# Layer 0 attention: two probability chains added on VectorE, one sum on TensorE, and the output bank copied by ScalarE

## The chip, the cores and the metric

The kernel runs on the eight cores of one Trainium2 chip. Each core has TensorE (matmuls), VectorE, ScalarE, GpSimd and SyncE, which each work through a queue of their own in order, and the DMA queues. Four batches of 512 latent rows are split so that each core computes 256 rows of one batch; the cores do not exchange data. The metric is the device time of the slowest core in microseconds.

## The reference

Two cross-attention layers follow each other. The change lies in the first, which attends from 512 latents to 1601 context rows and the 512 latents themselves (2113 keys), with 16 heads of 32:

```python
h = jnp.concatenate([x, latents], axis=1)
q = (latents @ q_w + q_b).reshape(b, k_len, NH, DH)
kv = (h @ kv_w + kv_b).reshape(b, p + k_len, NH, DH, 2)
kmat, v = (kv[..., 0], kv[..., 1])
attn = jnp.einsum('bkhd,bnhd->bhkn', q, kmat) / DH
attn = jnp.where(full_mask[:, None, None, :], attn, -jnp.inf)
attn = jax.nn.softmax(attn.astype(jnp.float32), axis=-1).astype(q.dtype)
attn_out = jnp.einsum('bhkn,bnhd->bkhd', attn, v).reshape(b, k_len, H)
```

An output projection, a normalisation and a two-layer perceptron follow, and then the second attention layer with its own norm.

## The kernel before

Layer 0 works head by head on transposed scores: keys on the partitions (17 tiles of 128), the core's 256 latents along the free axis. A head takes five steps of up to four key tiles. `attention_plan` writes one list of items for all engines, and each engine's program walks through that list and takes the items that concern it, in that order. The letters are:

- A: a maximum round. TensorE multiplies 128 latents by a chunk of 424 (or 418) keys into one bank of `psR`, and VectorE reduces it to a maximum (line 693). Ten rounds per head, two heads ahead of use. N, H, G and L are VectorE's small reductions that finish a head's maxima.
- M: TensorE turns the maxima into rows (line 814), ScalarE copies them.
- B: the scores of a step into two banks of `psB` (line 829); P: ScalarE's exponential into `pt` (line 637), and for the short fifth step into `last_probabilities`.
- W: probabilities times values into the bank `psO`, with 32 output columns per matmul (line 844).
- Chains: GpSimd adds the probabilities of steps 0 and 1 into one chain, those of steps 2, 3 and 4 into another (lines 543 and 547).
- S and T: TensorE sums the two chains over the partitions with a matrix of ones, S starts the accumulation in one bank of `psR` and T ends it (lines 854 and 863); ScalarE copies the sums out (line 618).
- E: VectorE copies `psO` to `osb` (line 724), so that the next head's W can start.
- Y, R, X: every four heads, the sums are spread (line 870), VectorE takes two reciprocals (line 729), and the outputs are put together (lines 878 and 884) and multiplied (line 735).
- Q and J are projections for later heads and for layer 1, each read by ScalarE and split by VectorE (line 679).

`psR` has three banks (`NR = 3`), shared by Q, K, J, A, M, S and T (one place for both), Y and X in the order of the list: an item takes the bank of the item three places earlier and waits until that one has been read:

```python
if ring[item] > NR:
    last = in_ring[ring[item] - NR - 1]
    pe.wait_ge({"Q": s_split, "K": s_split, "J": s_split, "A": s_red, "M": s_rows, ...
```

The rounds A of a head are dealt out over the five steps. In a step the list holds B, half of the step's A, P, W where it is due, S, T and E at a head's end (two steps behind its last B), the other half of the A, and then what was put off to this step. M stands at the end of the third step. GpSimd has four chain buffers, so two heads' worth: a chain may be overwritten once T of two heads earlier is done.

Of the kernel before, what the change touches and what calls it, by code (L numbers as in the profile page):

```python
# [41 lines left out]
D = 512  # L42
# [107 lines left out]
def attention_plan(heads, chunks, pairs, per_group, prologue, extra, exp_lag, pv_lag, sums):  # L150

    plan = list(prologue)
    steps = [(h, p) for h in range(heads) for p in range(pairs)]
    queue, later = [], {}
    for i in range(len(steps) + pv_lag + 11):
        if i < len(steps):
            h, p = steps[i]
            if p == 0 and h + 2 < heads:
                queue = [("A", h + 2, qt, c) for qt in range(QT) for c in range(chunks)] + [("N", h + 2)]
            plan.append(("B", h, p))  # L160
            share = -(-len(queue) // (pairs - p))
            plan += queue[:share // 2]
            plan += extra.get((h, p), [])
        if 0 <= i - exp_lag < len(steps):
            plan.append(("P", *steps[i - exp_lag]))
        if 0 <= i - pv_lag < len(steps):
            h, p = steps[i - pv_lag]
            if p < pairs - 1 and p % 2:
                plan += [("W", h, p - 1), ("W", h, p)]
            if p == pairs - 1:  # L170
                if sums:
                    plan += [("S", h), ("T", h)]
                plan.append(("E", h))
                if h % per_group == per_group - 1:
                    g = h // per_group
                    later.setdefault(i + 2 + sums, []).append(("Y", g))
                    for n in range(QT):
                        later.setdefault(i + 3 + sums + n, []).append(("R", g, n))
                    later.setdefault(i + 3 + QT + sums, []).append(("X", g))
        if i < len(steps):  # L180
            plan += queue[share // 2:share]
            queue = queue[share:]
        plan += later.pop(i, [])
        plan += extra.get(i - len(steps), [])
        if i < len(steps) and steps[i][1] == pairs // 2 and steps[i][0] + 1 < heads:
            plan.append(("M", steps[i][0] + 1))
    assert not later

    out, open_steps = [], []
    for item in plan:  # L190
        out.append(item)
        if item[0] in ("A", "B") and open_steps:
            out.append(open_steps.pop(0))
        elif item[0] == "N":
            assert not open_steps
            open_steps = [("H", item[1]), ("G", item[1]), ("L", item[1])]
    assert not open_steps
    return out
# [161 lines left out]
def layer0_attention(nc, ctx, ios, keep, sem):  # L360
# [57 lines left out]
    s_rs, s_att = sem("l0_rsum"), sem("l0_att")  # L418
    s_rows, s_zero = sem("l0_max_rows"), sem("l0_zeros")
    s_padd, s_sum = sem("l0_chained"), sem("l0_sums")  # L420
    s_tot, s_mg = sem("l0_sums_copied"), sem("l0_max_plus_hi")

    ring = order(plan, "Q", "K", "J", "A", "M", "S", "Y", "X")
    in_ring = [x for x in plan if x in ring]
    m_uses = order(plan, "Q", "K", "J", "M", "T", "Y", "X")
    kq = order(plan, "Q", "K", "J")
# [123 lines left out]
    def _(act):  # L550
# [13 lines left out]
        for item in plan:  # L564
# [44 lines left out]
            elif item[0] == "M":  # L609
                psM = psR[:, ring[item] % NR, :]  # L610
                act.wait_ge(s_m, m_uses[item])
                act.activation(qst[96:98, item[1] % SLOTS, :], psM[96:98, 0:L], ACT.Copy).then_inc(s_rows, 1)  # L612

            elif item[0] == "T":
                h = item[1]
                psM = psR[:, ring[("S", h)] % NR, :]
                act.wait_ge(s_m, m_uses[item])
                act.activation(totals(h), psM[:, 0:L], ACT.Copy).then_inc(s_tot, 1)

            elif item[0] == "Y":  # L620
                psM = psR[:, ring[item] % NR, :]
                act.wait_ge(s_m, m_uses[item])
                if item[1]:
                    act.wait_ge(s_att, item[1])
                else:
                    act.wait_ge(s_vout, T0)
                act.activation(rsum[:, :], psM[:, 0:L], ACT.Copy).then_inc(s_sum, 1)

            elif item[0] == "P":
                _, h, p = item  # L630
                n, full = bb[("B", h, p)], FULL0 * h + p
                act.wait_ge(s_b, n)
                if p < FULL0:
                    if full >= NPT0:
                        act.wait_ge(s_pv, full - NPT0 + 1)
                        act.wait_ge(s_padd, adds_through(*divmod(full - NPT0, FULL0)))
                    act.activation(pt[:, full % NPT0, :], score_banks(n), ACT.Exp, scale=1.0 / D0).then_inc(s_exp, 1)  # L637
                else:
                    r = rows(T0 - 1, N0)
                    if h >= NLAST0:  # L640
                        act.wait_ge(s_m, m_uses[("X", (h - NLAST0) // 4)])
                        act.wait_ge(s_padd, ADDS * (h - NLAST0 + 1))
                    act.activation(plast[0:r, h % NLAST0, :], score_banks(n)[0:r, 0:L], ACT.Exp, scale=1.0 / D0).then_inc(s_exp, 1)

    @block.vector
    def _(dve):
        dve.memset(ones[:, :], 1.0).then_inc(s_ones, 1)
        for item in plan:
# [67 lines left out]
                with nc.allow_low_precision(reason="an exact difference of two numbers, rounded once"):  # L716
                    dve.tensor_reduce(mz[:, h % 2, :, 97], nmax[:, h % 2, :, :], AX.X, ALU.add).then_inc(s_ml, 1)

            elif item[0] == "E":
                h = item[1]  # L720
                dve.wait_ge(s_pv, FULL0 * (h + 1))
                if h >= NOSB0:
                    dve.wait_ge(s_m, m_uses[("X", (h - NOSB0) // 4)])
                dve.tensor_copy(osb[:, h % NOSB0, :], psO[:, 0:L]).then_inc(s_osb, 1)

            elif item[0] == "R":
                _, g, i = item
# [10 lines left out]
    def _(pe):  # L738
        for item in plan:
            k = item[0]  # L740
            if item in ring:
                psM = psR[:, ring[item] % NR, :]
                if ring[item] > NR:
                    last = in_ring[ring[item] - NR - 1]
                    pe.wait_ge({"Q": s_split, "K": s_split, "J": s_split, "A": s_red, "M": s_rows, "S": s_tot, "Y": s_sum, "X": s_att}[last[0]],
                               kq[last] if last in kq else aa[last] if last in aa else last[1] + 1)
            if item in to_dram:

# [97 lines left out]
                                   start=(p == 0), stop=(p == FULL0 - 1), skip_group_check=True)  # L846
                mm.then_inc(s_pv, 1)

            elif k == "S":
                h = item[1]  # L850
                c = chains[len(CHAINS) * h % NCH]
                pe.wait_ge(s_padd, adds_through(h, CHAINS[0][-1]))
                for q in range(TPS):
                    pe.matmul(psM[32 * q:32 * q + 32, 0:L], ones[:, :], c[:, L * q:L * q + L],
                              start=True, stop=False, skip_group_check=True)

            elif k == "T":
                h = item[1]
                psM = psR[:, ring[("S", h)] % NR, :]
                pe.wait_ge(s_padd, ADDS * (h + 1))  # L860
                c = chains[(len(CHAINS) * h + 1) % NCH]
                for q in range(TPS):
                    mm = pe.matmul(psM[32 * q:32 * q + 32, 0:L], ones[:, :], c[:, L * q:L * q + L],
                                   start=False, stop=True, skip_group_check=True)
                mm.then_inc(s_m, 1)

            elif k == "Y":
# [820 lines left out]
```

## Time and profile before

| | us |
|---|---|
| median of three runs | 601.85 |
| lowest, highest | 601.03, 603.55 |
| the profiled execution | 601.39 |
| its span, slowest core | 599.5 |
| spans of all cores | 587.7 to 599.5 |
| TensorE, VectorE, ScalarE, GpSimd busy | 549.3, 385.8, 299.7, 229.8 |

The span runs from the first to the last instruction of a core; the execution's time has some 2 us around it. Busy times are averages over stages with different limits: the loop over heads in layer 0 runs from about 130 to 284 us of the span, the middle to about 370, layer 1 behind it. In the rows further down, a line of a timeline gives the start, the duration, the engine, the line of the code, the operation with what it writes and reads, how many instructions were merged, and in brackets how long the engine was idle before and what ended that.

### The profile page before, as it was taken

What the parts mean: (1) busy time and instruction counts of PE and PEld (TensorE: products, weight loads), DVE (VectorE), ACT (ScalarE), POOL (GpSimd) and SP (SyncE); (2) the same over time, 40 slices, a digit from 0 to 9 for tenths busy, and PEclk for the clock granted to TensorE, in tenths of its full rate; (3) what the DMA queues carried; (4) which work ended last, traced back from release to release, by engine and by line L of the source; (5) the groups of instructions that cost most, each with busy time, mean ns of one, the idle gap of its engine ahead of it and who ended that gap; (6) DMA issues with size and microseconds to landing.
All of it is one profiled execution on the core that took longest, in us unless ns stands there. A gap on an engine that the chain in (4) does not pass through costs nothing. (4 is left out here: it accounts for less than half of the span.)

```text
span 599.5 us, 10013 instructions; the slowest of 8 cores (587.7 to 599.5 us)
## 1 busy us (share of the span) xinstructions
PE 549.3 (92%) x3568; PEld 346.3 (58%) x3568; DVE 385.8 (64%) x1029; ACT 299.7 (50%) x398; POOL 229.8 (38%) x132
## 2 busy tenths in 40 slices
PE   2699999988999999999489998999999999999993
PEld 1588788975665656554278877554444444444330
DVE  0554235455778777713269872978889889889545
ACT  0422121234656656662023322178897888888750
POOL 0211121015556657581000013294665465646201
PEclk9999999989999999999899999579999999999998
DMA  8922178213434534303765644733141240300000
GB/s 216 269 108 83 42 177 214 76 47 88 103 92 106 123 82 114 95 2 106 139 233 173 208 170 58 181 48 36 22 55 22 36 50 7 43 0 2 1 0 35
DMA packets 28062, 54.85 MB, mean 91 GB/s; under 512 B 5629, under 2 KB 17854, under 8 KB 26094
## 3 DMA queue, kind: packets, MB, share of 16 engines
q1 hardware_dynamic: 20238, 47.06, 33.5%
q10 hardware_dynamic: 7776, 7.17, 3.8%
q8 instruction: 28, 0.46, 0.3%
q14 instruction: 20, 0.16, 0.1%
HBM read 35.33 MB, written 7.02 MB: 71 GB/s over the span
## 5 line engine op out<-in xcount | busy, mean ns | idle before, releaser
L1408 DVE CUSTOM_DVE_ANT_0 tile_b<-l_psR,maskN 128x400 f32<-128x400 f32 (+1 forms) x256 | 133.3, 570 | 26.9 <-PE l_psR L1489 26.4
L1337 POOL TENSOR_TENSOR l_pt<-l_pt,l_maskT 128x1024 f32<-128x1024 f32 (+1 forms) x42 | 100.1, 2392 | 64.2 <-ACT l_pt L1363 64.2
L693 DVE TENSOR_REDUCE l_acc<-l_psR 128x1 f32<-128x424 f32 (+1 forms) x160 | 90.7, 590 | 29.0 <-PE l_psR L804 27.7
L637 ACT ACTIVATE l_pt<-l_psB 128x1024 f32<-128x1024 f32 x64 | 65.3, 1024 | 35.8 <-PE l_psB L829 35.3
L1489 PE MATMUL l_psR<-split_w,qst 64*128 64x400 f32 (+1 forms) x256 | 74.1, 462 | 2.8 <-DVE l_acc L1408 0.8
L1378 ACT ACTIVATE l_pt<-l_pt 128x1024 f32<-128x1024 f32 x64 | 67.3, 1057 | 13.1 <-DVE l_pt L1434 6.7
L1489 PEld LDWEIGHTS l_psR<-split_w,qst 64*128 64x128 f32 x256 | 35.4, 197 | 60.8 <-DVE l_acc L1408 46.3
L1535 PE MATMUL l_psO<-l_pt,V 128*32 128x512 f32 (+1 forms) x416 | 59.4, 604 | 0.8 <-ACT l_pt L1372 0.4
L804 PE MATMUL l_psR<-l_kst,l_qst 128*128 128x424 f32 (+1 forms) x160 | 57.4, 397 | 2.8 <-issue 2.3
L792 PE MATMUL l_psB<-l_wvs,l_tok 128*128 128x512 f32 (+1 forms) x204 | 52.1, 410 | 4.5 <-DVE l_wvs L653 4.5
L543 POOL TENSOR_TENSOR l_chains<-l_pt 128x1024 f32<-128x1024 f32 x16 | 38.0, 2378 | 41.6 <-ACT l_pt L637 40.9
L526 POOL TENSOR_TENSOR l_tok<-hT,l_tok 128x1024 fp32r<-128x1024 f32 (+1 forms) x9 | 18.2, 2025 | 90.7 <-ACT l_tok L607 90.7
L1517 PE MATMUL l_psB<-qst,split_w 64*128 64x512 f32 (+1 forms) x208 | 50.9, 426 | 0.3 <-ACT qst L1356 0.3
L592 ACT ACTIVATE tile_c<-l_psR,consts 128x256 fp32r<-128x256 f32 (+1 forms) x27 | 12.3, 457 | 77.2 <-PE l_psR L755 73.9
L829 PE MATMUL l_psB<-l_qst,l_kst 128*128 128x256 f32 (+1 forms) x272 | 48.1, 294 | 2.2 <-ACT l_qst L612 1.5
L543 POOL TENSOR_TENSOR tile_c<-l_pt 128x1024 f32<-128x1024 f32 x16 | 39.0, 2438 | 27.2 <-ACT l_pt L637 27.2
L1521 PE MATMUL l_psB<-l_maskP,identR 128*128 128x512 f32 x160 | 48.8, 427 | 0.0
L792 PEld LDWEIGHTS l_psB<-l_wvs,l_tok 128*128 128x128 f32 (+1 forms) x204 | 39.1, 193 | 15.5 <-POOL l_tok L526 5.7
L1372 ACT ACTIVATE l_pt<-l_psB 128x1024 f32<-128x1024 f32 x40 | 40.9, 1022 | 12.8 <-PE l_psB L1521 12.4
L829 PEld LDWEIGHTS l_psB<-l_qst,l_kst 128*128 128x128 f32 (+1 forms) x272 | 40.8, 192 | 6.6 <-issue 3.8
L1363 ACT ACTIVATE l_pt<-l_psB 128x1024 f32<-128x1024 f32 (+1 forms) x42 | 42.8, 1018 | 1.4 <-PE l_psB L1517 1.2
L804 PEld LDWEIGHTS l_psR<-l_kst,l_qst 128*128 128x128 f32 x160 | 28.8, 194 | 22.1 <-DVE l_acc L693 11.2
(146 smaller groups left out, 815.9 us busy)
## 6 DMA issues: line engine op xcount, KB each, us to landing
l_kst<-l_later_keys SPq DMA_DIRECT2D x36, 264.1 KB, 4.2
mid_w<-in_w SPq DMA_DIRECT2D x32, 256.0 KB, 4.5
l_later_keys<-tile_c ACTq DMA_DIRECT2D x24, 256.0 KB, 3.1
split_w<-proj SPq DMA_DIRECT2D x48, 100.1 KB, 3.7
l_kst<-proj SPq DMA_DIRECT2D x12, 264.1 KB, 3.9
l_qst<-proj SPq DMA_DIRECT2D x64, 32.0 KB, 2.2
tile_c<-in_wo SPq DMA_DIRECT2D x2, 1024.0 KB, 7.3
maskN<-in_maskN SPq DMA_DIRECT2D x2, 800.5 KB, 6.7
```

The lines of the kernel that those rows point to most:

```text
L543: pool.tensor_tensor(into, pt[:, (full - 1) % NPT0, :], pt[:, full % NPT0, :], ALU.add).then_inc(s_padd, 1)
L637: act.activation(pt[:, full % NPT0, :], score_banks(n), ACT.Exp, scale=1.0 / D0).then_inc(s_exp, 1)
L693: dve.tensor_reduce(acc[:, h % 2, qt, c:c + 1], psR[:, ring[item] % NR, 0:w], AX.X, ALU.max).then_inc(s_red, 1)
L792: mm = pe.matmul(psB[0:r, t % 4, :], tok[:, t // 2 % 2, a, ko, t % 2 * P:t % 2 * P + r], wvs[:, c, ko, :], start=(ko == 0 and a == c), sto ...
L804: pe.matmul(psM[:, 0:CH0[c + 1] - CH0[c]], qst[:, s, qt * P:(qt + 1) * P], kst[:, s, CH0[c]:CH0[c + 1]], start=True, stop=True).then_inc(s ...
L829: mm = pe.matmul(score_banks(n)[0:r, at:at + L], kst[:, s, kt * P:kt * P + r], qst[:, s, :], start=True, stop=True)
L1337: pool.tensor_tensor(probabilities(n, r), probabilities(n, r), mask_of(t, r), ALU.add).then_inc(s_padd, 1)
L1378: act.activation(probabilities(n, r), probabilities(n, r), ACT.Exp).then_inc(s_exp, 1)
L1408: dve.tensor_tensor_reduce(junk[:, n % 2, 0:hi - lo], bank(at)[:, 0:hi - lo], maskN[:, qt % QT, lo:hi], 1.0, -3e38, ALU.add, ALU.max, acc[ ...
L1489: pe.matmul(bank(item)[:, 0:CH1[c + 1] - CH1[c]], qst[half, s, qt * P:(qt + 1) * P], kst[half, p % KSLOTS, CH1[c]:CH1[c + 1]], start=True, ...
L1517: mm = pe.matmul(psB[0:r, 2 * (n % 2) + e, :], kst[half, p % KSLOTS, t * P:t * P + r], qst[half, s, :], start=True, stop=item not in by_pe ...
L1535: mm = pe.matmul(psO[32 * q:32 * q + 32, :], V1[0:r, x, kv, :], pt[0:r, n % NPT1, 512 * e:512 * e + 512], start=(x < 2), stop=(x >= T1 - 2 ...
```

## The change

For each head a new item D on VectorE adds the first chain into the second. S goes; T alone sums the joined chain, starts and ends its accumulation, and has a ring place of its own. E is done by ScalarE and stands ahead of D. T comes two steps behind D, and Y, R and X of a group two steps later than before.

```diff
             if p == pairs - 1:
-                if sums:
-                    plan += [("S", h), ("T", h)]
-                plan.append(("E", h))
+                plan += [("E", h), ("D", h)]
+                later.setdefault(i + 2, []).append(("T", h))
                 if h % per_group == per_group - 1:
                     g = h // per_group
-                    later.setdefault(i + 2 + sums, []).append(("Y", g))
+                    later.setdefault(i + 4 + sums, []).append(("Y", g))
                     for n in range(QT):
-                        later.setdefault(i + 3 + sums + n, []).append(("R", g, n))
-                    later.setdefault(i + 3 + QT + sums, []).append(("X", g))
+                        later.setdefault(i + 5 + sums + n, []).append(("R", g, n))
+                    later.setdefault(i + 5 + QT + sums, []).append(("X", g))
...
-    ring = order(plan, "Q", "K", "J", "A", "M", "S", "Y", "X")
+    ring = order(plan, "Q", "K", "J", "A", "M", "T", "Y", "X")
...
+            elif item[0] == "E":
+                h = item[1]
+                act.wait_ge(s_pv, FULL0 * (h + 1))
+                if h >= NOSB0:
+                    act.wait_ge(s_m, m_uses[("X", (h - NOSB0) // 4)])
+                act.activation(osb[:, h % NOSB0, :], psO[:, 0:L], ACT.Copy).then_inc(s_osb, 1)
...
-            elif item[0] == "E":
+            elif item[0] == "D":
                 h = item[1]
-                dve.wait_ge(s_pv, FULL0 * (h + 1))
-                if h >= NOSB0:
-                    dve.wait_ge(s_m, m_uses[("X", (h - NOSB0) // 4)])
-                dve.tensor_copy(osb[:, h % NOSB0, :], psO[:, 0:L]).then_inc(s_osb, 1)
+                first, second = (chains[(len(CHAINS) * h + i) % NCH] for i in range(2))
+                dve.wait_ge(s_padd, ADDS * (h + 1))
+                dve.tensor_tensor(second, first, second, ALU.add).then_inc(s_one, 1)
...
-            elif k == "S":
-                h = item[1]
-                c = chains[len(CHAINS) * h % NCH]
-                pe.wait_ge(s_padd, adds_through(h, CHAINS[0][-1]))
-                for q in range(TPS):
-                    pe.matmul(psM[32 * q:32 * q + 32, 0:L], ones[:, :], c[:, L * q:L * q + L],
-                              start=True, stop=False, skip_group_check=True)
-
             elif k == "T":
                 h = item[1]
-                psM = psR[:, ring[("S", h)] % NR, :]
-                pe.wait_ge(s_padd, ADDS * (h + 1))
+                pe.wait_ge(s_one, h + 1)
                 c = chains[(len(CHAINS) * h + 1) % NCH]
                 for q in range(TPS):
                     mm = pe.matmul(psM[32 * q:32 * q + 32, 0:L], ones[:, :], c[:, L * q:L * q + L],
-                                   start=False, stop=True, skip_group_check=True)
+                                   start=True, stop=True, skip_group_check=True)
                 mm.then_inc(s_m, 1)
```

In the changed file the lines of the engines' programs have moved by six or so: A's matmul is line 810, M's 820, B's 835, W's 850, T's 860, the reduction 700, the small reduction L 724, D 730.

TensorE, one head, before, from the second W of a head to M:

```order
L844 MATMUL l_psO<-l_pt,l_V 32x256 x8
L804 MATMUL l_psR<-l_kst,l_qst 128x424 x2
L829 MATMUL l_psB<-l_qst,l_kst 128x256 x4
L804 MATMUL l_psR<-l_kst,l_qst 128x424
L854 MATMUL l_psR<-tile_c,l_ones 32x256 x4
L863 MATMUL l_psR<-tile_c,l_ones 32x256 x4
L804 MATMUL l_psR<-l_kst,l_qst 128x418
L829 MATMUL l_psB<-l_qst,l_kst 128x256 x4
L804 MATMUL l_psR<-l_kst,l_qst 128x424 x2
L814 MATMUL l_psR<-identR,l_mz 98x128 x2
```

And after, from the first W of a head, where T (line 860) now is, to the A of 418 columns (B, two A and M follow as above):

```order
L850 MATMUL l_psO<-l_pt,l_V 32x256 x8
L810 MATMUL l_psR<-l_kst,l_qst 128x424
L860 MATMUL l_psR<-l_chains,l_ones 32x256 x4
L835 MATMUL l_psB<-l_qst,l_kst 65x256
L810 MATMUL l_psR<-l_kst,l_qst 128x418
L835 MATMUL l_psB<-l_qst,l_kst 128x256 x4
L810 MATMUL l_psR<-l_kst,l_qst 128x424
L850 MATMUL l_psO<-l_pt,l_V 32x256 x8
L810 MATMUL l_psR<-l_kst,l_qst 128x424 x2
L835 MATMUL l_psB<-l_qst,l_kst 128x256 x4
L810 MATMUL l_psR<-l_kst,l_qst 128x424
L810 MATMUL l_psR<-l_kst,l_qst 128x418
```

The two A on either side of the sums are neighbours now; T stands between an A and the short B of the same head's fifth step.

VectorE, one head, before (L717 is L, the last of the small reductions):

```order
L717 TENSOR_REDUCE l_mz<-l_nmax 128x2
L693 TENSOR_REDUCE l_acc<-l_psR 128x1 x2
L724 COPY l_osb<-l_psO 128x256
L693 TENSOR_REDUCE l_acc<-l_psR 128x1 x6
L700 TENSOR_REDUCE l_nmax<-l_acc 128x2
```

And after:

```order
L724 TENSOR_REDUCE l_mz<-l_nmax 128x2
L700 TENSOR_REDUCE l_acc<-l_psR 128x1 x2
L730 TENSOR_TENSOR tile_c<-tile_c 128x1024
L700 TENSOR_REDUCE l_acc<-l_psR 128x1 x6
L707 TENSOR_REDUCE l_nmax<-l_acc 128x2
```

D stands where the copy stood, ahead of the reduction of the 418-column A.

VectorE at the end of layer 0, before (line 679 splits the projections J, 729 is the reciprocal, 735 the last multiply):

```order
L724 COPY l_osb<-l_psO 128x256
L679 SCALAR_TENSOR_TENSOR proj<-l_psR,consts,proj 128x400 x2
L729 RECIPROCAL proj<-proj 128x128 x2
L679 SCALAR_TENSOR_TENSOR proj<-l_psR,consts,proj 128x401
L735 TENSOR_TENSOR attnT<-l_psR,proj 128x256
```

And after:

```order
L730 TENSOR_TENSOR tile_c<-tile_c 128x1024
L686 SCALAR_TENSOR_TENSOR proj<-l_psR,consts,proj 128x400 x2
L686 SCALAR_TENSOR_TENSOR proj<-l_psR,consts,proj 128x401
L735 RECIPROCAL proj<-proj 128x128 x2
L741 TENSOR_TENSOR attnT<-l_psR,proj 128x256
```

The two reciprocals have moved behind the last split.

## Rows read from the trace of the kernel before

**Rows 1.** Busy us by stage: TensorE, loads, VectorE, ScalarE, GpSimd, clock, DMA share, GB/s.

```profile
153.00:284.00 131.00, 127.29 (x1192) 78.78 (x1188) 85.43 (x197) 75.36 (x106) 77.59 (x42) 1.00 0.36 90
```

**Rows 2.** Timeline, TensorE: starts of M (line 814), seven of fourteen.

```profile
142.41 0.37 PE L814 MATMUL l_psR<-identR,l_mz 128*98 128x128 f32 x2
...
154.16 0.37 PE L814 MATMUL l_psR<-identR,l_mz 128*98 128x128 f32 x2
...
170.17 0.38 PE L814 MATMUL l_psR<-identR,l_mz 128*98 128x128 f32 x2
...
190.04 0.37 PE L814 MATMUL l_psR<-identR,l_mz 128*98 128x128 f32 x2
...
234.13 0.38 PE L814 MATMUL l_psR<-identR,l_mz 128*98 128x128 f32 x2
...
241.94 0.38 PE L814 MATMUL l_psR<-identR,l_mz 128*98 128x128 f32 x2
...
259.21 0.31 PE L814 MATMUL l_psR<-identR,l_mz 128*98 128x128 f32 x2
```

**Rows 3.** Timeline of all engines, the end of one plain head.

```profile
239.08 0.74 POOL L547 TENSOR_TENSOR tile_c<-tile_c,l_last_probabilities 65x256 f32<-65x256 f32 x1
...
239.63 1.09 DVE L693 TENSOR_REDUCE l_acc<-l_psR 128x1 f32<-128x424 f32 x2
239.71 1.02 ACT L637 ACTIVATE l_pt<-l_psB 128x1024 f32<-128x1024 f32 x1 [1.23 <-PE l_psB L829]
239.79 0.64 PE L854 MATMUL l_psR<-tile_c,l_ones 128*32 128x256 f32 x8
...
240.25 0.61 PE L863 MATMUL l_psR<-tile_c,l_ones 128*32 128x256 f32 x8
240.64 0.41 DVE L724 COPY l_osb<-l_psO 128x256 f32<-128x256 f32 x1
240.79 0.46 PE L804 MATMUL l_psR<-l_kst,l_qst 128*128 128x418 f32 x1
240.81 2.39 POOL L543 TENSOR_TENSOR l_chains<-l_pt 128x1024 f32<-128x1024 f32 x1 [0.98 <-ACT l_pt L637]
240.93 0.38 ACT L618 ACTIVATE tile_b<-l_psR 128x256 f32<-128x256 f32 x1 [0.20 <-PE l_psR L863]
...
241.29 1.26 DVE L693 TENSOR_REDUCE l_acc<-l_psR 128x1 f32<-128x417 f32 x2 [0.24 <-PE l_psR L804]
...
241.56 0.55 PE L804 MATMUL l_psR<-l_kst,l_qst 128*128 128x424 f32 x2
```

**Rows 4.** Groups by line and shape, VectorE: count, then busy us, mean ns.

```profile
L1434 DVE TENSOR_TENSOR l_pt<-l_psB,l_maskT 128x1024 f32<-128x1024 f32 x13 | 15.9, 1220 | 0.0
...
L1024 DVE TENSOR_TENSOR mid_xo<-tile_a,mid_ob 128x512 f32<-128x512 f32 x2 | 1.3, 688 | 11.3 <-DMA mid_b<-in_b 11.3
```

**Rows 5.** Line 653, shortest, median and longest ns; and GpSimd's timeline.

```profile
L653 DVE TENSOR_TENSOR l_wvs<-tile_c,l_wvs x4: 678/680/2252, 18.7 to 22.1; 128x512 fp32r<-128x512 f32 x4
...
18.20 2.18 POOL L526 TENSOR_TENSOR l_tok<-hT,l_tok 128x1024 fp32r<-128x1024 f32 x1 [16.95 <-ACT l_tok L607]
```

**Rows 6.** Timeline, TensorE: a projection Q, and the first half of X.

```profile
208.92 1.89 PE L771 MATMUL l_psR<-hT,tile_a 128*128 128x256 f32 x8
...
217.03 0.64 PE L878 MATMUL l_psR<-l_osb,consts 128*32 128x256 f32 x8 [0.17 <-DVE l_acc L693]
```

**Rows 7.** Timeline, VectorE, the end of layer 0.

```profile
280.76 1.75 DVE L729 RECIPROCAL proj<-proj 128x128 f32<-128x128 f32 x2
```

**Rows 8.** TensorE idle in its timeline, and busy us by stretch with the granted clock.

```profile
128.35 1.22 PE L829 MATMUL l_psB<-l_qst,l_kst 128*128 128x256 f32 x4 [1.50 <-ACT l_qst L612]
...
129.00:131.00 2.00, 2.00 (x9) 1.93 (x9) 1.04 (x3) 1.02 (x1) 0.00 (x0) 0.50 0.00 0
...
311.90 0.39 PE L1156 MATMUL mid_psS<-mid_nhi,split_w 128*128 128x256 f32 x1 [1.57 <-DVE qst L1071]
...
313.00:316.00 3.00, 3.00 (x21) 2.68 (x21) 1.50 (x5) 1.68 (x4) 0.00 (x0) 1.00 0.00 0
```

More of the change, by code:

```diff
@@ L420, in layer0_attention @@
     s_padd, s_sum = sem("l0_chained"), sem("l0_sums")
+    s_one = sem("l0_chains_added")
     s_tot, s_mg = sem("l0_sums_copied"), sem("l0_max_plus_hi")
-    ring = order(plan, "Q", "K", "J", "A", "M", "S", "Y", "X")
+    ring = order(plan, "Q", "K", "J", "A", "M", "T", "Y", "X")
     in_ring = [x for x in plan if x in ring]
@@ L615, in _ @@
                 h = item[1]
-                psM = psR[:, ring[("S", h)] % NR, :]
+                psM = psR[:, ring[item] % NR, :]
                 act.wait_ge(s_m, m_uses[item])
                 act.activation(totals(h), psM[:, 0:L], ACT.Copy).then_inc(s_tot, 1)
+            elif item[0] == "E":
[4 more added lines that the diff above has]
+                act.activation(osb[:, h % NOSB0, :], psO[:, 0:L], ACT.Copy).then_inc(s_osb, 1)
             elif item[0] == "Y":
@@ L744, in _ @@
                     last = in_ring[ring[item] - NR - 1]
-                    pe.wait_ge({"Q": s_split, "K": s_split, "J": s_split, "A": s_red, "M": s_rows, "S": s_tot, "Y": s_sum, "X": s_att}[last[0]],
+                    pe.wait_ge({"Q": s_split, "K": s_split, "J": s_split, "A": s_red, "M": s_rows, "T": s_tot, "Y": s_sum, "X": s_att}[last[0]],
                                kq[last] if last in kq else aa[last] if last in aa else last[1] + 1)
@@ L847, in _ @@
                 mm.then_inc(s_pv, 1)
-            elif k == "S":
-                h = item[1]
-                c = chains[len(CHAINS) * h % NCH]
-                pe.wait_ge(s_padd, adds_through(h, CHAINS[0][-1]))
-                for q in range(TPS):
-                    pe.matmul(psM[32 * q:32 * q + 32, 0:L], ones[:, :], c[:, L * q:L * q + L],
-                              start=True, stop=False, skip_group_check=True)
             elif k == "T":
                 h = item[1]
-                psM = psR[:, ring[("S", h)] % NR, :]
-                pe.wait_ge(s_padd, ADDS * (h + 1))
+                pe.wait_ge(s_one, h + 1)
                 c = chains[(len(CHAINS) * h + 1) % NCH]
```

## The prediction

> **What bounds the kernel now.** The change touches layer 0's attention loop alone, so I read that stretch first: the table of busy time by stage, then the starts of one recurring instruction, then one head instruction by instruction. By the stage table TensorE is busy 127.29 of the 131 us from 153 to 284, at its full 2.4 GHz (granted clock 1.00), and VectorE 85.43 [rows 1]. That looks like a TensorE bound, which any removed matmul would shorten. The next two views say that it is not so simple. Each head passes once through M (line 814), which turns the maxima of the next head; the reader should take the starts of M as a clock. There are 14 of them from 142.41 to 259.21, so 13 gaps of 116.80 us together, and a plain one is 7.81 us, from 234.13 to 241.94 [rows 2]. In the third view [rows 3] the end of that plain gap is decided on VectorE. M takes the bank of psR that was used three ring places earlier: that of the maximum round (A) of 418 columns that TensorE issues at 240.79. Its reduction starts at 241.29 (that row holds more than one; one takes 0.60) and so ends at 241.89, and M starts at 241.94. TensorE itself arrives at the same moment, from the two A that start at 241.56. Both engines meet here with nothing to spare. Where VectorE is later, TensorE stops: in a head with a reciprocal in VectorE's queue, X stands 0.17 us for a reduction [rows 6].
>
> **What goes.** S, four matmuls per head (its row holds eight, since each stands in two records), starts at 239.79 and T at 240.25 [rows 3]: S holds TensorE 0.46 us, 16 times, 7.4 us in all. The bank's copy E, 0.41 us, leaves VectorE.
>
> **What moves.** T stands two steps later, behind an A. From T's start at 240.25 to the A behind it at 240.79 is 0.54 us; I take that as its price in the new place too, since the number of changes between blocks of 32 and of 128 columns stays the same. E goes to ScalarE, behind the exponential that ends at 240.73 (239.71 + 1.02) and ahead of the next one; T's copy of the same size, 0.38 us at 240.93, leaves that place [rows 3]. So E costs nothing there, and the wait of TensorE worked out below would cover its 0.4 us. W of the next head, which needs E, and the A that needs T's bank, stand two steps and three ring places behind. No DMA moves inside the loop; SP's wait for the last T moves with it, in the tail, with a load that is needed only after the barrier.
>
> **What comes.** D, a VectorE add of 128x1024 with both inputs in SBUF, stands where E stood. No such row exists. The nearest are 1220 ns for 128x1024 with one input in PSUM and 688 ns for 128x512 with both in SBUF [rows 4], so 1.22 to 1.38 us; I take 1.22, which has the size of D. GpSimd's last chain add for the head ends at 239.82 (239.08 + 0.74), 0.8 us before VectorE gets to D, so D's own wait is free [rows 3]. Nothing in the rows makes D shorter than the copy that it replaces. Its upper end is further away: of four VectorE subtractions with two SBUF inputs half or more took 0.68 us and one 2252 ns [rows 5]. The first of them started at 18.7, under a GpSimd add that ran from 18.20 to 20.38; with 2.25 us it ended some 0.55 us behind that add. So such an operation can be held as long as a GpSimd add is under way. In the plain head GpSimd's next add starts at 240.81, and VectorE is at the place of D at 240.64 [rows 3]. Both follow the same matmuls, so D should be first by 0.17 us in every head, and GpSimd should be the one that waits, for which it has room (idle for 0.98 us before that add). If D came second it would end about 1.1 us (0.55 for half the width) behind a 2.39 us add, at 244.3 instead of 241.86: 2.4 us more.
>
> The Trainium skill (SBUF — State Buffer, Who interferes with whom) says that a VectorE instruction with two SBUF inputs contends with a GpSimd instruction that reads SBUF, and that the one that issues first blocks the other. The 2252 ns row agrees for GpSimd first; no row here shows VectorE first. By that rule the order of 0.17 us decides between the forecast and the third rival.
>
> **One plain head, before and after.** Up to S at 239.79 TensorE runs without a stop, and T now stands in that stretch, so everything to there is 0.54 us later. The reductions follow at once, so D starts at 240.64 + 0.54 = 241.18. Records overlap by 0.08 us (the two reductions ahead end at 239.63 + 1.09 = 240.72, E starts at 240.64), so D holds VectorE 1.14 us. The reduction of the 418-column A starts at 242.32, ends at 242.92, and M starts at 242.97. **The gap is 8.84 us instead of 7.81**, 1.03 us longer: 0.54 for T and 0.49 for D. TensorE would be ready for M at 241.94 - 1.00 (S and T, 239.79 to 240.79) + 0.54 = 241.48, and waits 1.5 us. S's 0.46 us is lost in that wait: the matmuls taken away ran beside VectorE's copy and reductions, and the add put in lies on the path that releases TensorE.
>
> **The sum over the loop**, by the starts of M [rows 2]:
> - The first M is 0.49 us later (no T ahead of it yet). The gap behind it is 11.75 us, because TensorE stands there for the keys of a later head; those transfers do not move, so the second M, at 154.16, comes only about 0.25 us later than before: +0.25.
> - Six plain gaps: two from 154.16 to 170.17, 16.01 us, and four among the 51.90 us from 190.04 to 241.94, which also hold a pair of heads like the one from 170.17 to 190.04 (19.87), so 32.03. Together 48.04; at 8.84 each 53.04: +5.0. (Before, some are longer than 7.81 by small waits for the same kind of transfer; the longer head hides those.)
> - Two pairs with a projection Q, the sums' Y and the output X. After: Y falls into the new wait and leaves one A between the release and M, 0.19 (half of 241.56 to 241.94); Q's matmuls take 1.89 [rows 6]; X is eight matmuls like S and T, 1.00. So 8.84 + 0.19 + 1.89 + 8.84 + 1.00 = 20.76 for 19.87: +0.9 each, +1.8.
> - The last pair, 17.27 us to 259.21, without Q. Its first head is 9.03. Its second has no maxima left to stop M: 8.84 less the wait of 1.5, less seven A at 0.19, plus X, 7.0. Together 16.0: -1.2.
> - The last two heads: VectorE is free, S is saved, and exponentials hold TensorE for part of it: -0.5 of the possible -0.9.
> - The tail: before, the two reciprocals (1.75 us) run under a projection, ahead of the last split [rows 7]. With Y two steps later they stand behind that split, between it and the last multiply: 1.75 less S's 0.46, +1.3.
>
> Sum: +6.65 us. The stages behind begin at a barrier and move as a whole. The profiled execution took 601.39 us for a span of 599.5, so 608.0; the median of the three times shown is 0.46 us above it: **608.5 us**.
>
> **The rivals.**
> 1. *TensorE is the bound after all*, and VectorE finds the time for D in its idle 45 us. For it speak the busy shares; against it that M starts 0.05 us behind a reduction already now. It would give 16 x 0.46 = 7.4 less and the tail's 1.75 more: 596 us, 8%. If VectorE catches up in about half of the heads, the two cancel within 3 us: 10%.
> 2. *The clock falls.* The new wait leaves TensorE idle for up to 1.5 us per head. An idle 1.50 us before 128.35 was followed by a granted clock of 0.50 (1.2 GHz) from 129 to 131; after an idle 1.57 us before 311.90 the clock was 1.00 [rows 8]. So it can go either way. In 3 us at half clock 1.5 us are lost; in 4 of 13 heads that is 6 us more, in all 13 20 us: 614 to 628. 20%.
> 3. *GpSimd comes first at D*, in all heads: 2.4 us more in 12 heads, 29 us, 637 us; with D slowed by half its length instead, 616. Against it stands the order of 0.17 us. 12%.
>
> **How the numbers follow.** The forecast's own range, 604 to 613, has half the chance: D from 1.14 to 1.38 us, T's price from 0.45 to 0.65, each over ten heads or so, and the end and the tail, 1 us each. Rivals 2 and 3 lie above, rival 1 and the half case below. The range from 602 to 626 leaves out rival 1 and part of the half case (11%) and the upper parts of rivals 2 and 3 (9%). About 0.5% of 601.85, 3 us, is what a measurement of this kernel can tell from no change: faster, below 598.8, 8%; within, 10%; slower, above 604.9, 82%.
>
> **What the profile after should show.** In plain heads M every 8.8 us, with TensorE idle 1.2 to 1.5 us ahead of it and released by a reduction; D at 1.2 us, with GpSimd's next add held until D has ended, about 1.1 us behind its exponential; VectorE's busy time up by about 13 us (16 times 1.22 - 0.41); the reciprocals of the last group behind the last split. D at 3 us and more would show rival 3, a granted clock well under 1.00 from 153 to the end of the loop rival 2, plain gaps near 7.4 us rival 1. The forecast is wrong if M is not held by the ring as read, or if D finds room outside the stretch from the reductions to M.

## The result and the profile after

The changed kernel takes **608.7 us** (median of four, 607.26 to 609.4) against 601.44 us (600.01 to 603.55) for the kernel before on the same chip: ratio **1.011, 95% interval 1.008 to 1.014**, so slower. The profiled execution took 609.4 us, its slowest core (core 0) has a span of 607.5. All times and ratios below leave out runs in which one die ran disturbed at a lower clock; the recorded expectations name 669.6 and 598.8 us, medians with such runs in them, for what is 669.3 and 598.7 us here.

The loop by the stage table [rows 1], changed kernel:

```profile
153.00:291.00 138.00, 122.07 (x1071) 74.10 (x1064) 94.24 (x194) 74.92 (x118) 86.35 (x43) 1.00 0.35 85
```

The stage, taken up to about the barrier in both kernels, is 7 us longer. TensorE is idle for 15.9 us of it where it was idle for 3.7, and the clock stays at its upper level. M (line 820) in TensorE's timeline, with the idle time ahead of it in brackets [rows 2]:

```profile
142.53 0.39 PE L820 MATMUL l_psR<-identR,l_mz 128*98 128x128 f32 x2 [1.17 <-DVE l_acc L700]
151.62 0.39 PE L820 MATMUL l_psR<-identR,l_mz 128*98 128x128 f32 x2 [1.18 <-DVE l_acc L700]
...
169.54 0.39 PE L820 MATMUL l_psR<-identR,l_mz 128*98 128x128 f32 x2 [1.18 <-DVE l_acc L700]
...
190.62 0.39 PE L820 MATMUL l_psR<-identR,l_mz 128*98 128x128 f32 x2 [1.18 <-DVE l_acc L700]
...
238.58 0.39 PE L820 MATMUL l_psR<-identR,l_mz 128*98 128x128 f32 x2 [1.18 <-DVE l_acc L700]
...
263.88 0.31 PE L820 MATMUL l_psR<-identR,l_mz 128*98 128x128 f32 x2
```

A plain gap is now 8.97 us (the next M after 238.58 is at 247.56), and M stands 1.17 or 1.18 us in front of a reduction, always the same. That plain head in the timeline of all engines [rows 3]:

```profile
240.63 0.46 PE L810 MATMUL l_psR<-l_kst,l_qst 128*128 128x424 f32 x1
...
241.02 0.64 PE L860 MATMUL l_psR<-l_chains,l_ones 128*32 128x256 f32 x8
...
241.76 0.35 PE L810 MATMUL l_psR<-l_kst,l_qst 128*128 128x418 f32 x1
...
245.61 0.77 PE L810 MATMUL l_psR<-l_kst,l_qst 128*128 128x424 f32 x2
245.78 0.38 ACT L625 ACTIVATE l_osb<-l_psO 128x256 f32<-128x256 f32 x1
245.78 1.21 DVE L730 TENSOR_TENSOR tile_c<-tile_c 128x1024 f32<-128x1024 f32 x1
245.92 0.19 PEld L810 LDWEIGHTS l_psR<-l_kst,l_qst 128*128 128x128 f32 x1 [0.24 <-DVE l_acc L700]
245.96 3.27 POOL L543 TENSOR_TENSOR l_chains<-l_pt 128x1024 f32<-128x1024 f32 x1 [2.02 <-ACT l_pt L644]
...
246.92 1.60 DVE L700 TENSOR_REDUCE l_acc<-l_psR 128x1 f32<-128x417 f32 x3
247.56 0.39 PE L820 MATMUL l_psR<-identR,l_mz 128*98 128x128 f32 x2 [1.18 <-DVE l_acc L700]
```

D starts 0.18 us ahead of GpSimd's add and takes 1.21 us. The reduction that frees M's bank is queued behind D (246.92 to 247.5), and M follows at 247.56. GpSimd's add starts on time but lasts 3.27 us instead of 2.39: it is held while D runs. This is so in thirteen heads, in which GpSimd's add starts 0.17 or 0.18 us behind D and takes 3.27 to 3.33 us; in the last three heads the two don't meet in this way. By the groups by line and shape (busy us, mean ns) no D is held; there are eight more of the other chain buffer, also 1216 ns. GpSimd's mean of 2869 ns mixes the held first add of a head with the second, which takes 2.4 us:

```profile
L730 DVE TENSOR_TENSOR l_chains<-l_chains 128x1024 f32<-128x1024 f32 x8 | 9.7, 1216 | 7.2 <-POOL l_chains L547 7.2
...
L543 POOL TENSOR_TENSOR tile_c<-l_pt 128x1024 f32<-128x1024 f32 x16 | 45.8, 2869 | 18.4 <-ACT l_pt L644 18.4
```

The end of layer 0 on VectorE [rows 7]: last split, the two reciprocals, last multiply.

```profile
287.51 0.64 DVE L686 SCALAR_TENSOR_TENSOR proj<-l_psR,consts,proj 128x401 fp32r<-128x401 f32 x1 [2.83 <-ACT proj L592]
288.06 1.75 DVE L735 RECIPROCAL proj<-proj 128x128 f32<-128x128 f32 x2
289.92 0.42 DVE L741 TENSOR_TENSOR attnT<-l_psR,proj 128x256 f32<-128x256 f32 x1
```

The first instruction behind the barrier is a GpSimd memset of V: at 284.16 us before and at 290.63 us now, so layer 0 is 6.47 us longer on this core.

### The profile page after: what moved, and what is told of

The parts are those of the page before. It is cut to its first block and busy times, and to the rows that moved or that the text cites. A ratio compares the mean times of both kernels' runs of the same rounds, so it can differ in the third digit from the quotient of the medians.

```text
span 607.5 us, 9773 instructions; the slowest of 8 cores (597.9 to 607.5 us)
## 1 busy us (share of the span) xinstructions
PE 549.0 (90%) x3440; PEld 345.9 (57%) x3440; DVE 399.3 (66%) x1029; ACT 301.5 (50%) x414; POOL 242.0 (40%) x132
## 5 line engine op out<-in xcount | busy, mean ns | idle before, releaser
L1375 ACT ACTIVATE l_pt<-l_pt 128x1024 f32<-128x1024 f32 x64 | 67.2, 1057 | 12.9 <-DVE l_pt L1431 6.8
L543 POOL TENSOR_TENSOR l_chains<-l_pt 128x1024 f32<-128x1024 f32 x16 | 43.4, 2711 | 42.2 <-ACT l_pt L644 42.2
L543 POOL TENSOR_TENSOR tile_c<-l_pt 128x1024 f32<-128x1024 f32 x16 | 45.8, 2869 | 18.4 <-ACT l_pt L644 18.4
L1369 ACT ACTIVATE l_pt<-l_psB 128x1024 f32<-128x1024 f32 x40 | 40.9, 1022 | 14.2 <-PE l_psB L1518 13.9
L761 PE MATMUL l_psR<-l_tok,l_wks 128*128 128x256 f32 (+1 forms) x324 | 40.9, 282 | 0.7 <-DVE tile_c L686 0.7
```

Source lines behind the costliest of these rows:

```text
L543: pool.tensor_tensor(into, pt[:, (full - 1) % NPT0, :], pt[:, full % NPT0, :], ALU.add).then_inc(s_padd, 1)
L1375: act.activation(probabilities(n, r), probabilities(n, r), ACT.Exp).then_inc(s_exp, 1)
```

## The experiments

Times are medians; the six plain gaps, D in the loop and the idle time ahead of M in plain heads are read on core 0. The kernel before was measured anew beside each batch of runs (medians of 600.1 to 601.0 us), and the ratios go by that.

| kernel | us | ratio to before | plain gaps | D | idle ahead of M |
|---|---|---|---|---|---|
| before | 601.4 | | 7.79 to 8.42 | none | none |
| changed | 608.7 | 1.011 (1.008 to 1.014) | 8.95 to 8.98 | 1.21 | 1.18 |
| E alone moved | 599.5 | 0.997 (0.994 to 1.0005) | 7.78 to 8.16 | none | none |
| half of D | 603.7 | 1.004 (1.001 to 1.007) | 8.42 to 8.45 | 0.68 | 0.64 |
| T in the wait | 603.7 | 1.006 (1.002 to 1.010) | 8.25 to 8.27 | 1.22 | 0.62 |
| E back on VectorE | 669.3 | 1.114 (1.107 to 1.120) | 12.9 to 14.2 | 3.27 or 3.34 | 3.57 |
| D one reduction later | 661.0 | 1.096 (1.090 to 1.103) | 12.2 to 13.7 | 3.12 or 3.17 | none |
| E back, GpSimd held | 620.1 | 1.032 (1.029 to 1.035) | 9.30 or 10.84 | 1.22 | 1.50 |
| D behind M | 598.7 | **0.995 (0.992 to 0.999)** | 7.40 to 8.45 | 1.22 | none |
| same, E on VectorE at the end | 598.7 | 0.996 (0.993 to 0.9995) | 7.40 to 8.67 | 1.22 | none |
| D behind M, E back on VectorE | 597.2, 598.9 (two executions) | none | 7.47 to 7.84 | 1.21 | none |

**E alone moved.** The kernel before with this part of the change only:

```diff
-                dve.tensor_copy(osb[:, h % NOSB0, :], psO[:, 0:L]).then_inc(s_osb, 1)
...
+                act.activation(osb[:, h % NOSB0, :], psO[:, 0:L], ACT.Copy).then_inc(s_osb, 1)
```

> The kernel before with one part of the change alone: E, the copy of psO, goes from VectorE to ScalarE; S, T and their places stay. Theory (M is released by the ring, and TensorE arrives at the same moment as the reduction): taking 0.41 us off VectorE ahead of the reductions lets nothing start earlier, because TensorE, with S and T in its queue, reaches M at 241.94 as before. The plain gap between two M stays 7.8 us and the time about 601.4 us; where ScalarE holds TensorE in the last two heads it may cost 0.3 to 0.7 us. Rival (the sum of VectorE's work sets the pace): the plain gap falls by 0.4 us, and 13 gaps make about 5 us, 596 us.

M in TensorE's timeline:

```profile
215.25 0.39 PE L814 MATMUL l_psR<-identR,l_mz 128*98 128x128 f32 x2
223.04 0.37 PE L814 MATMUL l_psR<-identR,l_mz 128*98 128x128 f32 x2
```

The gap is 7.79 us; the interval of the ratio includes 1. Taking 0.41 us off VectorE frees nothing in the plain heads, so the sum of its work does not set their pace. Only the two pairs with Q and X, in which M waited 0.24 us for a reduction before, are 0.35 us shorter each (19.52 for 19.87), and the last pair 0.31 (16.96 for 17.27), about 1 us in all. From the last M to the barrier it is 24.96 us against 24.95, so E on ScalarE costs nothing in the last heads either.

**Half of D.**

```diff
-                dve.tensor_tensor(second, first, second, ALU.add).then_inc(s_one, 1)
+                dve.tensor_tensor(second[:, 0:512], first[:, 0:512], second[:, 0:512], ALU.add).then_inc(s_one, 1)
```

> The changed kernel with D cut to the first 512 of 1024 columns; the first chain's other 512 columns are left out of the sums. Theory (D lies on the path to M with all its length): D takes about 0.69 us instead of 1.22, the plain gap falls by 0.53 to 8.44 us and 12 to 13 heads make about 6.5 us, so 602 us. GpSimd's next add, which waits for D, should fall from 3.3 to about 2.8 us. Rival (T's place or TensorE's interrupted run is the cause, D's length is not): gaps stay 8.97 us, 608.7 us.

Timelines of VectorE, GpSimd and TensorE:

```profile
238.24 0.68 DVE L730 TENSOR_TENSOR tile_c<-tile_c 128x512 f32<-128x512 f32 x1
...
238.42 2.74 POOL L543 TENSOR_TENSOR l_chains<-l_pt 128x1024 f32<-128x1024 f32 x1 [2.01 <-ACT l_pt L644]
...
239.48 0.39 PE L820 MATMUL l_psR<-identR,l_mz 128*98 128x128 f32 x2 [0.64 <-DVE l_acc L700]
```

D is 0.53 us shorter, the wait ahead of M and the plain gap fall by 0.54, and GpSimd's held add by 0.53. D lies on the path to M with its whole length.

**T in the wait.**

```diff
-                later.setdefault(i + 2, []).append(("T", h))
+                (mid if h + 1 < heads else later).setdefault(i + (5 if h + 1 < heads else 2), []).append(("T", h))
...
+        plan += mid.pop(i, [])
         if i < len(steps):
             plan += queue[share // 2:share]
```

The lines left out put Y, R and X of all but the last four heads one step later.

> The changed kernel with T taken from the step after next to the place where S and T stood before, one head later, so that it lies behind the A whose reduction follows D, in the stretch in which TensorE otherwise waits ahead of M. D and E stay. Theory (the plain gap of 8.97 us is the old 7.81, D's 0.49 and some 0.65 for T ahead of the reductions): T costs nothing in the wait, the plain gap falls to about 8.3 us, 10 to 13 heads make about 7 us, and the time is about 602 us. Rival (T's place costs nothing, D costs all of the 1.16 us): the gap stays about 8.97 us and the time 608.7 us.

```profile
230.53 0.39 PE L821 MATMUL l_psR<-identR,l_mz 128*98 128x128 f32 x2 [0.61 <-DVE l_acc L701]
238.78 0.39 PE L821 MATMUL l_psR<-identR,l_mz 128*98 128x128 f32 x2 [0.62 <-DVE l_acc L701]
```

The gap falls to 8.25 us, 0.71 to 0.72 less than in the changed kernel. So T, put ahead of the reductions, costs 0.71 us there and nothing in the wait. The time is 603.7, not 602, since only the six plain gaps gain that much (4.3 us); a pair with Q and X takes 20.86 us for 21.08. Half of D and T's place each take back 5.0 of the 7.3 us.

**E back on VectorE.** The changed kernel with the copy ahead of D:

```diff
...
+                dve.tensor_copy(osb[:, h % NOSB0, :], psO[:, 0:L]).then_inc(s_osb, 1)
             elif item[0] == "D":
```

> The changed kernel with E back on VectorE, ahead of D. Theory (D and what stands ahead of M's reduction on VectorE is the path): one more operation there, 0.41 us less 0.08 us of overlap, lengthens the plain gap from 8.97 to 9.30 us; 13 gaps make about 4.3 us, 613 us. Rival (the gap is set by TensorE or by T's place, VectorE has room): the gap stays 8.97 us, 608.7 us.

Timeline of all engines, and the stage table from 200 to 240 us:

```profile
236.73 0.41 DVE L724 COPY l_osb<-l_psO 128x256 f32<-128x256 f32 x1
...
236.90 2.35 POOL L543 TENSOR_TENSOR l_chains<-l_pt 128x1024 f32<-128x1024 f32 x1 [2.81 <-ACT l_pt L637]
237.06 3.27 DVE L730 TENSOR_TENSOR tile_c<-tile_c 128x1024 f32<-128x1024 f32 x1
...
240.89 0.59 PE L820 MATMUL l_psR<-identR,l_mz 128*98 128x128 f32 x2 [3.57 <-DVE l_acc L693]
...
200.00:240.00 40.00, 30.11 (x219) 17.37 (x218) 28.17 (x48) 14.98 (x20) 16.44 (x9) 0.80 0.30 70
```

Both expectations missed by 56 us and more. The copy makes D late by 0.33 us, so GpSimd is first, by 0.16 us. D then takes 3.27 us and ends 1.08 us behind the end of GpSimd's add: the third rival, called up by a copy of 0.41 us. And TensorE, idle for 3.57 us in each head, is granted only 0.80 of its clock over these heads: behind M the matmuls go at half clock.

**D one reduction later**, so that GpSimd is first without E:

```diff
-                plan += [("E", h), ("D", h)]
+                plan.append(("E", h))
+                later.setdefault(i, []).append(("D", h))
...
```

> The changed kernel with D one reduction later: behind the reduction of the 418-column A, about 0.6 us behind the start of GpSimd's next chain add instead of 0.17 us ahead of it. In the tail Y, R and X of the last four heads come two steps earlier than in the changed kernel (that part alone: about 1.4 us less from the last M to the barrier). Theory (two such additions do not run side by side, the one that is issued first holds the other): D's record is 3 us or more, the reductions behind it and with them M of the same gap wait, plain gap 10.5 us or more, about 628 us. The Trainium skill (SBUF — State Buffer, Who interferes with whom) states such an order of blocking. Rival (they share, D keeps 1.2 us): M is released before D has to run, the plain gap falls to about 7.8 us, 597 us.

```profile
233.70 2.36 POOL L545 TENSOR_TENSOR l_chains<-l_pt 128x1024 f32<-128x1024 f32 x1 [3.67 <-ACT l_pt L646]
234.02 3.12 DVE L732 TENSOR_TENSOR tile_c<-tile_c 128x1024 f32<-128x1024 f32 x1
...
237.71 0.72 PE L812 MATMUL l_psR<-l_kst,l_qst 128*128 128x424 f32 x1 [2.63 <-DVE l_acc L702]
```

D ends 1.08 us behind the end of GpSimd's add again. It comes after M's release here, so the A behind M waits (2.63 us) instead of M. The blocking side was right; the price was 33 us too low. The half clock (granted clock 0.76 to 0.84 by stage from 153 to 320 us) was not in it; how much of the 33 us is due to it was not separated. From the last M to the barrier it is 25.34 us instead of the 26.75 of the changed kernel: with Y, R and X of the last heads two steps earlier, 1.4 us of the tail is gone.

**E back, GpSimd held.** The run of 669.3 us with one wait more, which keeps D first:

```diff
                 if p == CHAINS[chain_of(p)][1]:
+                    if h >= 1 and p == CHAINS[0][1]:
+                        pool.wait_ge(s_one, h)
```

> The run with the copy back on VectorE ahead of D (669.6 us; there D started 0.16 us behind GpSimd's next chain add and took 3.27 us), with one edit more: GpSimd's first add of a head waits until D of the head before has ended, so that D is always first. Nothing else moves. Theory (the order of those two additions alone made that run slow; the copy itself costs its 0.33 us): D 1.22 us, plain gap 8.97 + 0.33 = 9.30 us, no half clock in the loop, about 613 us. Rival (the copy and D together are too much for VectorE, or ScalarE's relief is what counts): plain gap 11 us or more, 640 to 670 us.

Timeline, and the stage table of the 3 us behind two M, both with 1.50 or 1.51 us idle ahead of them:

```profile
240.30 1.22 DVE L732 TENSOR_TENSOR l_chains<-l_chains 128x1024 f32<-128x1024 f32 x1
...
241.65 2.39 POOL L545 TENSOR_TENSOR tile_c<-l_pt 128x1024 f32<-128x1024 f32 x1 [4.28 <-ACT l_pt L639]
242.07 0.39 PE L822 MATMUL l_psR<-identR,l_mz 128*98 128x128 f32 x2 [1.50 <-DVE l_acc L695]
...
198.66 0.39 PE L822 MATMUL l_psR<-identR,l_mz 128*98 128x128 f32 x2 [1.51 <-DVE l_acc L695]
...
198.80:201.80 3.00, 3.00 (x33) 1.58 (x34) 2.01 (x4) 1.41 (x3) 2.96 (x2) 1.00 0.15 31
242.30:245.30 3.00, 3.00 (x23) 1.49 (x22) 1.33 (x3) 1.40 (x2) 2.63 (x2) 0.54 0.16 33
```

A wait that adds nothing to VectorE's work takes 49 us off. The order of the two additions was the cause: D is 1.22 us again, and four gaps are 9.29 to 9.31, as expected. The time missed the 613 by 7.1 us, and the table says why: behind four of the ten waits of 1.5 us on this core the clock fell to half, and the head took 10.82 to 10.86 us (12.84 instead of 11.31 with a projection). The other seven cores have five or six heads as long as that, and one of them is the slowest (span 619.2 us, core 0 609.0).

**D behind M.** All of the change, in other places:

```diff
-                plan += [("E", h), ("D", h)]
-                later.setdefault(i + 2, []).append(("T", h))
+                last = h + 1 == heads
+                plan.append(("E", h))
+                mid.setdefault(i if last else i + 2, []).append(("D", h))
+                (later if last else mid).setdefault(i + (2 if last else 5), []).append(("T", h))
...
+        plan += mid.pop(i, [])
         if i < len(steps):
             plan += queue[share // 2:share]
```

> The changed kernel with D moved behind M: in VectorE's queue it stands behind the first reduction of the step after M, where M's release no longer waits for it, and T in the place where S and T stood, one head later; the tail of the last four heads as in the kernel before. All the operations of the change remain, only their places differ. Theory (VectorE has 45 us to spare, only the stretch from the reductions to M has none): the plain gap is bounded by TensorE alone, the old 7.81 us without S's 0.46, so 7.35 to 7.5 us, and the time 595 to 598 us, faster than both kernels. Rival (VectorE's order of work has no room for 1.2 us anywhere, or D falls under a GpSimd add there and takes 2 to 3 us): plain gap 7.9 us or more, 602 to 615 us.

```profile
237.12 0.67 PE L813 MATMUL l_psR<-l_kst,l_qst 128*128 128x424 f32 x2
...
237.63 0.31 PE L823 MATMUL l_psR<-identR,l_mz 128*98 128x128 f32 x2
...
239.20 1.22 DVE L733 TENSOR_TENSOR tile_c<-tile_c 128x1024 f32<-128x1024 f32 x1
...
239.87 2.78 POOL L546 TENSOR_TENSOR l_chains<-l_pt 128x1024 f32<-128x1024 f32 x1 [0.68 <-ACT l_pt L647]
...
153.00:278.00 125.00, 118.50 (x1059) 74.22 (x1056) 94.72 (x194) 75.39 (x118) 82.28 (x42) 1.00 0.38 94
```

M stands in front of nothing, and three of the six plain gaps are 7.40 to 7.50 us, as expected. The other three are 7.89 to 8.45 us. TensorE is idle there ahead of an A, as at 162.47:

```profile
162.47 0.43 PE L813 MATMUL l_psR<-l_kst,l_qst 128*128 128x424 f32 x1 [0.82 <-DVE l_acc L703]
```

The profile names a reduction, but the bank that this A takes had been read by 160.11 (the last of the reductions from 158.85). It is the first A of a head, the one that the code lets wait for that head's keys, and their transfers were issued from 155.49 to some 157 us, with 3.1 to 5.7 us from issue to landing in this trace. So with M out of the way every second plain head seems to be set by the transfer of keys; no run moved it. In the kernel before, three of the six were longer than 7.81 too. The six add up to 47.07 us for 48.03 before, 0.96 us less, and the two pairs with Q and X to 39.60 for 39.75. Most of the gain lies in the last pair: 14.98 us for 17.27.

The time, 598.7, is 0.7 us above the 595 to 598; it is 0.5% below the kernel before, with an interval that just leaves out no change. Three things eat the rest: the long plain gaps; the first gap of 12.07 us (11.9 to 13.1 on seven of the eight cores), with TensorE idle for 2.95 us ahead of the first A of a head, as in the kernel before on core 0; and the heads with X, where TensorE still waits 1.08 or 0.64 us ahead of such an A and once 0.39 us ahead of X. Whether the first gap can be had back was not tried.

**E on VectorE in the last two heads** of this kernel:

```diff
-            elif item[0] == "E":
+            elif item[0] == "E" and item[1] < H0 - 2:
                 h = item[1]
                 act.wait_ge(s_pv, FULL0 * (h + 1))
...
+            elif item[0] == "E" and item[1] >= H0 - 2:
+                h = item[1]
...
+                dve.tensor_copy(osb[:, h % NOSB0, :], psO[:, 0:L]).then_inc(s_osb, 1)
```

> As the run with D behind M, but E of the last two heads back on VectorE. Theory (in the last two heads ScalarE's exponentials hold TensorE, and E's 0.38 us on ScalarE lies uncovered there twice): about 0.7 us less from the last M to the barrier than in that run, the loop ahead of it the same. Rival (something else sets the last two heads): no change.

From the last M to the barrier 25.19 us, against 25.21: the rival. E on ScalarE isn't what those heads wait for.

**D behind M, E back on VectorE** in all heads:

```diff
-                act.activation(osb[:, h % NOSB0, :], psO[:, 0:L], ACT.Copy).then_inc(s_osb, 1)
...
+                dve.tensor_copy(osb[:, h % NOSB0, :], psO[:, 0:L]).then_inc(s_osb, 1)
             elif item[0] == "D":
```

> The run with D behind M (598.8 us, plain gap 7.42 us), with E back on VectorE, where it stands ahead of the reductions that release M, as in the kernel before; D stays behind M. Theory (whatever stands on VectorE between the first reductions and M's release is the path): M is released by the reductions as in the kernel before, the plain gap is 7.7 to 7.8 us, S's 0.46 us is lost again, and the time about 602 us; so the gain of the run with D behind M needs E's move too. Rival (that gain comes from S alone): plain gap 7.42 us, about 599 us. If D meets GpSimd's add in its new place because VectorE is later by E, D is 2 us or more and the gap 9 us.

Timeline, TensorE and VectorE:

```profile
237.05 0.46 PE L813 MATMUL l_psR<-l_kst,l_qst 128*128 128x418 f32 x1
...
237.33 0.41 DVE L727 COPY l_osb<-l_psO 128x256 f32<-128x256 f32 x1
...
237.66 2.38 DVE L696 TENSOR_REDUCE l_acc<-l_psR 128x1 f32<-128x417 f32 x4
...
238.30 0.39 PE L823 MATMUL l_psR<-identR,l_mz 128*98 128x128 f32 x2
```

My expectation fell, the rival stands: the gap is 7.47 us here, three of the six plain ones are 7.47 to 7.60 and none is above 7.84, and the two times are those of D behind M as far as two executions can say. Without S the 418-column A comes earlier and VectorE had 0.24 us to spare ahead of that reduction in the kernel before (the bracket in [rows 3], at 241.29). S and T ahead of this A were the path then, and E lay beside them. So E can stay on VectorE as long as D isn't there too.

D comes second to a GpSimd add once in this kernel, in the last head but one (the groups' shortest, median and longest ns):

```profile
L733 DVE TENSOR_TENSOR l_chains<-l_chains x8: 1212/1216/5811, 143.4 to 259.7; 128x1024 f32<-128x1024 f32 x8
```

That D starts at 259.65, 0.07 us behind the first of two GpSimd adds that follow each other without a pause until 264.38. It takes 5.81 us and ends 1.08 us behind the second add: it got no turn between them. VectorE has room there, and from the last M to the barrier it is 25.25 us, against 25.21 with D behind M.

## Why the prediction was right, and where it was off

The predicted time was 608.5 us, the measured one 608.7; the terms met less well than the sum. The measured ones compare the two profiled executions; they add up to 8.0 us where 6.65 were forecast, while the medians differ by 7.3.

| term (core 0), us | predicted | measured |
|---|---|---|
| second M | +0.25 | -2.54 |
| six plain gaps | +5.0 | +5.76 (53.80 for 48.04) |
| two pairs with Q and X | +1.8 | +2.39 (42.14 for 39.75) |
| last pair | -1.2 | -0.95 (16.32 for 17.27) |
| last M to the first J | -0.5 | +0.36 (10.40 for 10.04) |
| first J to the barrier | +1.3 | +1.44 (16.35 for 14.91) |
| behind the barrier | 0 | +1.5 |

- **What bounds the loop.** M is held by the reduction that frees its bank, and D stands on that way: shown by the wait of 1.18 us in every plain head, by half of D and by D behind M. The sentence that both engines met before "with nothing to spare" was wrong by the 0.24 us that VectorE had: E alone moved and E back behind D's new place both say so. That slack lay where D went, so it changed no term.
- **D.** 1.22 us taken, 1.21 measured; first by 0.17 read, by 0.17 or 0.18 measured in thirteen heads, and not held in any of the sixteen; GpSimd's add held, as forecast. The Trainium skill (SBUF — State Buffer, Who interferes with whom) says that of two such instructions the second is blocked until the first is done. The runs agree in both directions: GpSimd second 3.27 us for 2.39, VectorE second 3.27 and 3.12 us for 1.22.
- **T's new place** was the mis-sized term: 0.54 us taken from its old neighbourhood, 0.71 measured. From the A ahead of T to the 418-column A it is 1.13 us (240.63 to 241.76 above), and 0.42 us (232.56 to 232.98) where T stands in the wait. This covers the 0.13 us per plain gap (8.97 for 8.84). It would cover the excess of 0.3 us in each pair too, which was not tested.
- **The wait ahead of M** is 1.18, not 1.5 us. T's larger price doesn't explain that, since in its new place T delays TensorE and the reductions alike. The sum let TensorE reach M 0.38 us after the start of the last two A; their record lasts 0.77 us (245.61 to 246.38), since the second of them is itself held by a reduction (its weight load at 245.92 waits 0.24 us). So part of the wait lies one A earlier, and the gap stays as it is. Here the miss was kind: at 1.50 us (E back, GpSimd held) the clock fell behind four waits of ten, at 1.18 behind none. The second rival was one short copy away, and its price of 1.5 us per fall was right (10.84 for 9.30).
- **The third rival** did not come, but its condition and its margin were read rightly: a copy of 0.41 us ahead of D calls it up. Its price, 2.4 us per head and 637 us, was far too low (669.3 and 661.0), since the second rival comes with it: in a head of 13.9 us with D 2.05 us longer and the copy's 0.33, some 2.5 of the 4.9 us more are left, by my estimate for the half clock.
- **The first gap** failed. The plan left the 2.13 us that TensorE waited for keys at 147.83 in its place. In the changed kernel's profile that wait is absent on core 0 (gap 9.09 us); before, the other cores had 9.0 to 9.4 there too. So what the sum kept fixed was a wait of one core in one execution; a gap of that length comes on core 6 with E alone moved (11.68) and with T in the wait (11.54), and on seven cores with D behind M. What sets it stays open.
- **The last two heads** failed: no gain, +0.36. It isn't E (E alone moved; E on VectorE at the end). With T elsewhere the last gap and the way to the first J take 16.37 us together (T in the wait, and D behind M) against 17.46 in the changed kernel and 16.59 before, so T's early place is what costs here too; by which of the heads' waits was not tried.
- **The tail** was right in mechanism and size: the reciprocals stand behind the last split, +1.44 us, and 1.4 us go away with an earlier Y.
- **Behind the barrier** the stages did not "move as a whole": the first product behind a broadcast load came 1.8 us sooner against the barrier, layer 1 ended 3.3 us later. Stretches as far behind the barrier in both, kernel before and changed kernel, have:

```profile
376.00:400.00 24.00, 22.70 (x58) 13.09 (x58) 20.57 (x84) 9.43 (x12) 13.21 (x12) 0.57 0.72 140
```

```profile
382.47:406.47 24.00, 23.04 (x56) 13.35 (x55) 19.22 (x80) 9.69 (x12) 14.21 (x12) 0.50 0.72 137
```

The code there is the same, and the half clock lasts somewhat longer in this execution. That it explains all of the 3.3 us was not tested. So the near hit is partly luck: the first gap missed by -2.8 us, the stretch behind the barrier by +1.5, and the other terms together by +2.6.

On the mean of the eight cores the barrier moved further, from 280.2 to 289.4 us. Before, it stood between 276.4 and 284.2, now between 287.9 and 290.7. The metric takes the slowest core, and there it moved by 6.5 us; core 0, the slowest, was the only one with a long first gap before.

## What to carry to other kernels

A busy share of 97% doesn't say that removed work is won: find the instruction that is released last in a round and ask whether the added operation is queued ahead of its release. The change cost 7 us with T ahead of the reductions and the sixteen additions ahead of the release. With T moved it took 603.7 us, and with the additions behind the release as well 598.7; of these last 5 us some 1.4 belong to an earlier tail. When the longest wait is gone, look for the next one: here it seems to be the transfer of a head's keys. Where VectorE adds two SBUF operands beside a GpSimd add, look at which is issued first and by how much: a margin of 0.17 us was worth 49 us here (669.3 against 620.1), and a semaphore can hold the order. Price rivals together when one brings on the condition of another.

## What was not expected of the hardware

- The held instruction gets almost nothing done while the other runs: a VectorE add of 1.22 us ended 1.08 us behind GpSimd's end in three kernels, in the third behind two GpSimd adds in a row, with a record of 5.81 us. The profile shows no wait for it, only a record that starts on time and is too long. VectorE's reductions out of PSUM under a GpSimd add kept their 0.60 us (the one at 241.13 in the changed kernel, with GpSimd's add from 240.64 to 243.07).
- Idle times of 1.50 us, once per head of 9.3 us, were followed by half clock in four cases of ten; idle times of 1.18 us, once per head of 9.0 us, in none of ten.
